# Edge attention of a graph network: groups of 512 edges made of two pieces of 256, each of one source bin

## The edit

By source, a group of 512 edges now consists of two pieces of 256, each of its own bin: the first two of the four edges of a partition belong to the first piece, the last two to the second. Everything that was one per group becomes one per piece: entry, bin, first node, the load of ends (two DMAs of 128x4 numbers instead of one of 128x8), the sum of parts, and the accumulation. `turns_for(2)` gives 208 turns of four, 832 groups and 1664 pieces, 52 passes. Four banks take the place of two, one for each of a pair's four pieces, and each is used in every pair; DVE frees a bank after its own piece is added. For that `masked_ps` gives up two of its four banks, and the transposed one-hots alternate between the two that are left.

```diff
-PIECES = {"by_dst": 4, "by_src": 1}
+PIECES = {"by_dst": 4, "by_src": 2}
...
+SRC_PIECES = PIECES["by_src"]
+SRC_PIECE = GROUP // SRC_PIECES
+SRC_COLUMNS = PER // SRC_PIECES
...
-        masked_ps = ctx.enter_context(nc.psum_tensor("att_masked_ps", [P, HEADS, PER * P], F32))
+        masked_ps = ctx.enter_context(nc.psum_tensor("att_masked_ps", [P, 2, PER * P], F32))
...
-        part = [ctx.enter_context(nc.psum_tensor(f"att_part{s}", [P, 512], F32)) for s in range(2)]
+        part = [ctx.enter_context(nc.psum_tensor(f"att_part{s}", [P, 512], F32)) for s in range(4)]
...
                     sp.wait_ge(far_free[s], i + 1)
-                    sp.dma_start(ends[s], k.ends_by_src[bass.ds(at[s], GROUP), :].rearrange("(p j) w -> p j w", p=P)
-                                 ).then_inc(ends_in[s], 16)
+                    for h in range(SRC_PIECES):
+                        sp.dma_start(ends[s][:, h * SRC_COLUMNS:(h + 1) * SRC_COLUMNS, :],
+                                     k.ends_by_src[bass.ds(at[s % SLOTS * SRC_PIECES + h], SRC_PIECE), :].rearrange(
+                                         "(p j) w -> p j w", p=P)).then_inc(ends_in[s], 16)
...
-                    pool.wait_ge(ends_in[s], (i + 1) * 16)
+                    pool.wait_ge(ends_in[s], (i + 1) * (16 * SRC_PIECES))
...
+            def accumulate_next(i, q, n, at, before):
+
+                if before is not None:
+                    wait(before)
+                    free_part(n)
+                return accumulate(i, q, n, at)
+
+            def free_part(n):
+
+                if n % (SRC_PIECES // 2) == 0:
+                    dve.sem_inc(p_part_free[n // (SRC_PIECES // 2) - 1], 1)
...
                 if not (last and q >= PAIRS - 2):
                     n_local = local_nodes(i, q + 2)
                 if at is not None:
-                    wait(n_added)
-                    dve.sem_inc(p_part_free[q % 2], 1)
+                    n_added = accumulate_next(i, q - 2, ADDED // 2, at, n_added)
                 wait(n_less)
                 cap_scores(q)
+                if at is not None:
+                    for n in range(ADDED // 2 + 1, ADDED):
+                        n_added = accumulate_next(i, q - 2, n, at, n_added)
+                    wait(n_added)
+                    free_part(ADDED)
...
-                pe.wait_ge(p_part_free[q % 2], nth(i, q))
-                for g in range(2):
-                    for j in range(PER):
-                        last = pe.matmul(part[q % 2][:, g * HEADS * W:(g + 1) * HEADS * W], hot_pair(q)[:, g, j, :],
-                                         message_pair(q)[:, g * PER + j, :], start=(j == 0), stop=(j == PER - 1))
-                last.then_inc(p_part_ready[q % 2], 1)
+                for h in range(4):
+                    pe.wait_ge(p_part_free[h], i * PAIRS + q + 1)
+                    for j in range(2 * h % PER, 2 * h % PER + 2):
+                        at = j % 2 // SRC_COLUMNS * HEADS * W
+                        last = pe.matmul(part[h][:, at:at + HEADS * W], hot_pair(q)[:, h // 2, j, :],
+                                         message_pair(q)[:, h // 2 * PER + j, :], start=(j % SRC_COLUMNS == 0),
+                                         stop=(j % SRC_COLUMNS == SRC_COLUMNS - 1))
+                    last.then_inc(p_part_ready[h], 1)
```

More of the change, by code:

```diff
@@ L2206, in select, with mask, raise_maximum @@
                 dve.sem_inc(hot_ready[c], 1)
[L2208 to L2216, removed]
+            def mask(i, u):
+                c = u % 2
+                dve.wait_ge(absent_ready[c], unit_turn(i, u))
+                dve.tensor_tensor(masked[c][:, 0:SRC_COLUMNS], spread(absent[c][:], 2, HEADS),
+                                  spread(unit(u)[:, :, W:W + HEADS], 3, P), ALU.add).then_inc(masked_ready[c], 1)
+            def raise_maximum(i, u, at):
+                c = u % 2
                 own_steps.restart()
@@ L2284, in general_vector @@
             with loop(dve, 0, SRC_PASSES) as i:
[L2285 to L2298, removed]
+                for u in range(0, SRC_DEEP * SRC_PIECES, 2):
+                    at = bins_of(nc, mybir.EngineType.DVE, k, "by_src", i * (SRC_DEEP * SRC_PIECES) + u, 2)
+                    select(i, u)
+                    select(i, u + 1)
+                    mask(i, u)
+                    mask(i, u + 1)
+                    raise_maximum(i, u, at[0])
+                    raise_maximum(i, u + 1, at[1])
+                    edge_scores(i, u)
+                    edge_scores(i, u + 1)
+                    messages(i, u)
+                    messages(i, u + 1)
+                    accumulate(i, u, at[0])
+                    accumulate(i, u + 1, at[1])
         def general_tensor(pe):
@@ L2335, in spread_terms, with sum_nodes @@
                 last.then_inc(terms_spread[c], 1)
[L2337 to L2341, removed]
+            def sum_nodes(i, u):
+                c = u % 2
+                pe.wait_ge(message_ready[c], unit_turn(i, u))
+                pe.wait_ge(part_free[c], unit_turn(i, u))
+                for j in range(SRC_COLUMNS):
                     last = pe.matmul(part[c][:, 0:HEADS * W], hot[c][:, j, :], message[c][:, j, :],
-                                     start=(j == 0), stop=(j == PER - 1))
+                                     start=(j == 0), stop=(j == SRC_COLUMNS - 1))
@@ L2413, in bounded_vector @@
             dve.sem_inc(shorts_made, 1)
-            for c in range(2):
+            for c in range(4):
                 dve.sem_inc(p_part_free[c], 1)
@@ L2487, in one_pair @@
                 n_raw = raw_scores(i, q)
+                n_added = None
                 if at is not None:
-                    n_first = accumulate(i, q - 2, 0, at[0])
+                    for n in range(ADDED // 4):
+                        n_added = accumulate_next(i, q - 2, n, at, n_added)
                 wait(n_raw)
@@ L2492, in one_pair @@
                 if at is not None:
-                    wait(n_first)
-                    n_added = accumulate(i, q - 2, 1, at[1])
+                    for n in range(ADDED // 4, ADDED // 2):
+                        n_added = accumulate_next(i, q - 2, n, at, n_added)
                 if not (first and q < 1):
@@ L2524, in bounded_vector @@
             i, q = SRC_PASSES - 1, PAIRS - 1
-            at = bins(i * SRC_DEEP + SRC_DEEP - 4, 4)
             messages(i, q)
             for n in range(2):
-                wait(accumulate(i, q - 1 + n, 0, at[2 * n]))
-                wait(accumulate(i, q - 1 + n, 1, at[2 * n + 1]))
+                at = bins((i * SRC_DEEP + SRC_DEEP - 4 + 2 * n) * SRC_PIECES, ADDED)
+                n_added = None
+                for piece in range(ADDED):
+                    n_added = accumulate_next(i, q - 1 + n, piece, at, n_added)
+                wait(n_added)
+                free_part(ADDED)
         def bounded_tensor(pe):
```

191 lines of the change are left out of this document (104 added, 87 removed).

## The program it belongs to

```python
hp = jnp.einsum('nf,hfo->hno', h, w)                 # 4 heads
e = a_src[:, src] + a_dst[:, dst] + fc_b[0]
e = jax.nn.leaky_relu(e, negative_slope=0.2)
seg_max = jax.ops.segment_max(e.T, src, num_segments=n)
e = jnp.exp(e - seg_max.T[:, src])
seg_sum = jax.ops.segment_sum(e.T, src, num_segments=n)
att = e / seg_sum.T[:, src]
msg = att[:, :, None] * hp[:, dst, :]
agg = segment_sum of msg by src, for each head
out = agg.mean(axis=0) + bias
```

## The kernel as it stood

| what | value |
|---|---|
| median of 3 runs | 18588.48 us (18585.06 to 18592.0) |
| the profiled execution | 18573.11 us |
| its span | 18571.4 us |
| POOL, busy share of the span | 58% |
| PE, busy share | 65% |
| DVE, busy share | 69% |
| ACT, busy share | 46% |
| attention stage, first gather to last | 4719.7 to 9185.8 us |

### Its profile

How to read it: one execution, slowest core, us unless ns; L and a number is a source line. 1 busy time by engine, 2 the same in 40 slices (tenths; PEclk the granted TensorE clock), 3 DMA queues, 4 the chain that set the end, 5 groups by cost and what they waited for, 6 DMA issues and landing times. The chain is left out here.

```text
span 18571.4 us, 329440 instructions
## 1 busy us (share of the span) xinstructions
PE 12163.3 (65%) x75855; PEld 10273.7 (55%) x75857; DVE 12724.6 (69%) x29436; ACT 8594.0 (46%) x17507; POOL 10861.3 (58%) x10898
## 2 busy tenths in 40 slices
PE   1344444444455555555458888888888888888887
PEld 0343443444444444444435555555578888888887
DVE  8835445432333333333269998999899999999999
ACT  5622222222333333333248887888655555555554
POOL 4777777776677777777410000000078888888887
PEclk8555555555666666666579999999989999999998
DMA  2122332213111111111723332333222222222223
GB/s 68 15 32 38 44 44 34 37 24 15 19 17 17 17 17 17 17 17 17 11 75 105 105 106 89 105 106 105 84 50 45 45 45 45 45 45 45 45 45 41
DMA packets 2093199, 878.93 MB, mean 47 GB/s; under 512 B 1776185, under 2 KB 1887386, under 8 KB 2089372
## 3 DMA queue, kind: packets, MB, share of 16 engines
q1 hardware_dynamic: 1304906, 568.58, 11.9%
q0 software_dynamic: 321792, 237.88, 10.7%
q10 hardware_dynamic: 466260, 70.16, 2.5%
HBM read 815.65 MB, written 59.70 MB: 47 GB/s over the span
## 5 line engine op out<-in xcount | busy, mean ns | idle before, releaser
L2847 POOL DMA_INDIRECT conv_far<-conv_rows x3232 | 3066.1, 949 | 2859.9 <-DMA tile_ends<-ends_by_src,window_of_tile 2009.2
L2182 POOL DMA_INDIRECT att_far_all<-far_rows_of_nodes,att_ends x3520 | 3331.3, 946 | 1271.0 <-issue 1068.5
L843 POOL DMA_INDIRECT weighted_far<-in_x_dram,weighted_rows x3232 | 3303.8, 1022 | 996.9 <-issue 985.0
L1105 PE MATMUL weighted_total<-weighted_message,weighted_hot 128*128 128x33 f32 x6464 | 1544.5, 404 | 2562.3 <-ACT weighted_message L1157 2457.3
L1666 PE MATMUL hop_sums_ps<-hop_hots,place_i 128*96 128x512 bf16 x11904 | 2828.6, 381 | 385.4 <-issue 380.3
L2968 PE MATMUL conv_radial_a<-radial,conv_hidden 128*128 128x256 f32 x6464 | 2665.8, 498 | 375.4 <-DVE conv_products_b L3106 301.4
L1105 PEld LDWEIGHTS weighted_total<-weighted_message,weighted_hot 128*128 128x128 f32 x6464 | 1440.0, 328 | 2626.9 <-issue 2626.8
L1592 DVE TENSOR_SCALAR hop_hots<-hop_wide_iota,hop_nodes 128x512 bf16<-128x512 f16 x10416 | 2841.6, 335 | 2.6 <-PE hop_sums_ps L1666 2.6
L2428 DVE TENSOR_TENSOR att_p_local<-att_ends,first_node_by_src 128x8 bf16<-128x8 int32 x440 | 76.0, 173 | 3126.5 <-DMA att_far_all<-far_rows_of_nodes,att_ends 3126.5
L1666 PEld LDWEIGHTS hop_sums_ps<-hop_hots,place_i 128*96 128x96 bf16 x11904 | 1346.3, 123 | 1382.0 <-issue 473.2
L2968 PEld LDWEIGHTS conv_radial_a<-radial,conv_hidden 128*128 128x128 f32 x6464 | 1804.4, 327 | 437.1 <-issue 426.9
(11 more groups left out here) (349 smaller groups left out, 21720.6 us busy)
## 6 DMA issues: line engine op xcount, KB each, us to landing
hop_line<-sources_of_tiles SPq DMA_DIRECT2D x744, 512.0 KB
conv_weights<-weight_by_group SPq DMA_DIRECT2D x808, 128.0 KB
att_far_all<-far_rows_of_nodes,att_ends POOLq DMA_INDIRECT x3520, 2.4
weighted_far<-in_x_dram,weighted_rows POOLq DMA_INDIRECT x3232, 2.4
conv_rows<-edges_by_dst SPq DMA_DIRECT2D x3232, 4.0 KB
conv_far<-conv_rows POOLq DMA_INDIRECT x3232
codes<-codes ACTq DMA_DIRECT2D x14, 2048.0 KB, 6.9
codes<-codes ACTq DMA_DIRECT2D x56, 512.0 KB, 5.6
```

The costliest lines, as they stand in the source:

```text
L843: pool.indirect_dma_start(far[s][:, j, :], None, table, bass.IndirectOffsetOnAxis(ap=rows[s][:, j, 0:1].bitcast(I32), axis=0)).then_inc(ga ...
L1105: last = pe.matmul(total[:].rearrange("p n c -> p (n c)")[:, bass.ds(at[s % SLOTS * HALVES + j // COLUMNS], width)], hot[b][:, j, :], mess ...
L2182: pool.indirect_dma_start(far[s][:, j, :], None, k.far_dram, bass.IndirectOffsetOnAxis(ap=ends[s][:, j, 1:2], axis=0)).then_inc(gathered[s ...
L2847: pool.indirect_dma_start(far[s][:, j, :], None, k.conv_dram, bass.IndirectOffsetOnAxis(ap=rows[s][:, j, 0:1].bitcast(I32), axis=0)).then_ ...
```

## Forecast, written ahead of the run

POOL's gather stream, and the DMA engines among padding, were taken to bound the attention stage. 284.8 - 10 (ends loads) - 6 (drain) - 0.5 (start) = 268 us less than the median 18588.48, forecast 18320 us, range 18290 to 18425.

## On the chip

Faster: a run takes 1.5% less time than it did.

The changed kernel takes 18305.16 us in the median of four runs (18300.61 to 18307.18), the kernel before 18588.22 (18585.06 to 18592.0): a ratio of 0.9848, 95% interval 0.9835 to 0.986, 283 us less. 18320 was forecast.

What follows compares the result with a forecast made beforehand.

Steps and rivals of the forecast that it cites:

- The bound: Attention stage: POOL's stream of far-row gathers sets the pace, 10.006 us per pair; no computing engine is near its limit.
- Fewer groups: Attention stage's list: 832 groups instead of 880, 21 fewer real and 27 fewer padding; last pair taken up 284.8 us earlier.
- Padding at 6.63 us a group: End of the attention stage's list: padding groups run at the DMA engines' pace, 13.26 us per pair; about 180 us saved.
- The longer chain: PE, DVE and ACT behind each landing: dependent work fills 5.2 of a pair's 10.0 us, hidden among real edges.
- My price for lost cover: Attention stage pairs: if gathers no longer hid the longer chain, it would cost 2.1 us, 416 times.
- The drain: Three iterations behind the last landing: the longer chain is bare, costing 6 us, between 0 and 12.
- The ends loads among padding: Doubled loads of edge ends queue among padding and make POOL stand longer: 10 us, between 2 and 57.
- Ends loads setting the pace: Rival: among padding only one ends load gets through per 6.63 us, giving 18424 us; chance 0.13.
- One serial chain: Rival: new waits leave nothing overlapped in a pair, 12.2 us each, giving about 19200 us; chance 0.04.
- the main term: Attention stage: the 284.8 us saved up to the last pair's taking-up by having fewer real and padding groups.
- DVE holding POOL: Rival: POOL stands while DVE adds, 0.58 us per pair, giving 18553 us; chance 0.03 together with no fewer groups.

Runs made afterwards that it cites:

- less padding alone: The kernel before with its list cut at 832 groups in place of 880, nothing else changed: 18278.62 us beside 18604.78, ratio 0.9824.
- rows apart: The changed kernel with marker edges pointing to far nodes 0 to 511 instead of all to node 0: 18239.68 us beside 18574.57, ratio 0.9819.
- the bare kernels: The kernel before and the changed kernel, each with one gather per group in place of four: 15533.36 and 16150.65 us.
- doubled loads alone: The kernel before with each group's ends loaded by two DMAs of 256 edges, nothing else changed: 18611.35 us beside 18604.78, ratio 1.0002.
- second measurement: The changed kernel, unchanged, measured again on another chip (also called the repeat): 18287.73 us, ratio 0.9846 to the kernel before.
- second execution of the kernel before: The kernel before, unchanged, profiled once more: 18608.28 us, on a chip where its median is 18604.78 us.
- the moved adds: The changed kernel with all four adds of a pair ahead of DVE's wait for the next gathers: 18295.65 us beside 18574.57, ratio 0.9849.
- more padding: The changed kernel with its list kept at 880 groups, 48 more padding groups: 18650.55 us beside 18604.78, ratio 1.0024.

## Afterwards

### Why the prediction was right

*The bound.* That the stage is a stream of gathers with an issue pace of its own held: 10.01 us per pair before and after, and with one gather in place of four both kernels fell at once, to 3.32 and 4.99.

*Fewer groups.* 3328 gathers, pair 400 as the last all real one, 15 pairs with padding. The 284.8 us of this term were 280.6 in the two traces; 2.7 of the difference is the padding, below, and the rest is pairs of 10.010 instead of 10.006 us.

*Padding at 6.63 us a group.* Right in size (less padding alone brought 6.80 us per group on its chip) and it rests on gathers that all read one row, which the run with rows apart shows. The prediction had only the packet times, 75 and 737 ns, and left the cause open; these times are means over two kinds of packet, as the last section shows.

*The longer chain, 5.2 of 10 us.* Measured: raw scores at T+3.8 instead of T+4.1, DVE through at T+5.0, and 4.99 us per pair when laid bare. My price for lost cover was 2.1 us per pair; the bare kernels are 1.7 apart, at different clocks.

*The drain.* 6 us were put; 3.8 were measured.

*The ends loads among padding.* This is the term that was mis-sized: 10 us were taken, 2.7 measured. POOL did stand for ends as expected, and twice for long; but the gathers in flight, 20 us of them, outlasted it, and the engines stayed at 88.5%. The doubled loads alone gave 3.1 us over 57 padding groups. By the rule of turns that the Trainium skill gives ("DMA: Bandwidth & Descriptors", Queues, rings and completion order), an engine drains a whole packet, typically 9 to 17 descriptors, from one queue before it switches to another. A packet of the trace is smaller: the 144 of a load are, as I read them, one descriptor for each of 128 partitions and one more on each of 16 engines. So the prediction's count of turns, 18 for ends to 7.5 for gathers, doesn't follow from that rule, and no run here shows the turns themselves. What the runs show is that the pace among padding stayed that of the gathers.

The sum: by the traces the stage gives 280.6 - 3.8 = 277 us, where I took 268; the 9 us are ends loads and drain put too high, less a little of the main term. The medians give 283, and 288 in the second measurement. Where the 6 us between traces and medians come from is open. I took the padding's pace, 13.26 us per pair, from a single execution and set it beside medians of others. The second execution of the kernel before had 13.59 for its last ten pairs, and 27 groups at that pace are 4.5 us more, but on its chip this kernel takes 18604.78 us in the median, not 18588.22. The changed kernel's 15 pairs with padding took 200.8 us in the result's trace, and 201.4 and 201.6 where the kernel before takes 18575.3 and 18574.57 (the repeat and the moved adds). So the slower pace may well be that one chip's, and no run ties the rest down.

*The rivals.* Ends loads setting the pace: refuted by doubled loads alone and by more padding. One serial chain, 12.2 us: 4.99. DVE holding POOL: with 0.58 us more of DVE adds per pair, pairs kept their 10.01 us.

### What to carry to other kernels

When a stage is a stream of equal groups that one queue issues, count the groups first: rounding loss per bin and padding behind the last one are on the path at full price. What is added to the engines beside it is free as long as their own chain stays below the stream's period, here 5.0 of 10.0 us. Look at what padding reads, too: if all of it reads one row, it can cost more than real work, and pointing it at different rows is a small edit. And a wait of 2000 us that turns up with a change may be idle time that stood in another row before; compare the spacing of the work, not the waits.

### What the runs showed of the hardware

Gathers that all read the same row took 737 ns of an engine's time per packet in the mean, against 75 ns with rows spread over the table; with 512 neighbouring rows the share fell from 88.5% to 10.9%. Both means mix two kinds of packet. Among padding (8860 to 9180) the DMA view has this line too:

```profile
DMA packets 12506, 4.15 MB, mean 13 GB/s; under 512 B 9418, under 2 KB 12506, under 8 KB 12506
```

Of the 9418 short packets q1 has 6330, so 3088 belong to q0, half of its 6176. The other half carries the 3.96 MB, 1280 bytes each, 8 rows of 160 bytes. If a short one takes the 9 ns of q1's, a packet with data took about 1465 ns there, and by the same working (half of the packets short) about 141 ns among real edges; both are estimates from these rows.

Two chips ran the same kernel 30 us apart (18574.57 and 18604.78). The kernel before took 18604.10 us with a granted TensorE clock of 0.872 over the run, and 18604.19 us with 0.755, on the same chip: in this kernel the clock can't be read off the time.
